# Reordered steps around batch 1's hidden tiles, scales on GpSimd, and the split rest of down(2) inside the last gate/up

## The chip, the core and the metric

The kernel runs on one core of a Trainium2 chip. The metric is device time in microseconds (us), the median of several runs. One launch computes the whole block below; the host only lays the arrays out.

## The reference

Four batches (b = 0 to 3) of 256 time steps with 256 channels. A two-sided recurrence along time, a quotient, a gate, and then a feed-forward block that is added to x:

```python
decay = exp(-exp(w)) * (0.5 + 0.5 * sigmoid(sum(time_emb)))
ek, ekv = exp(min(k, 30)), exp(min(k, 30)) * v          # v is k here
a = a * decay + ekv_t ; b = b * decay + ek_t            # scanned forward and backward over time
euk = exp(min(u + k, 30))
num = nf + nb - ekv + euk * v
den = df + db - ek + euk
y   = sigmoid(x) * (num / max(den, 1e-8)) * (0.8 + 0.2 * tf)
g, u = (y @ gate_w.T) * gate_s, (y @ up_w.T) * up_s     # 704 inner channels
out = x + ((silu(g) * u) @ down_w.T) * down_s
```

The gate, up and down weights hold only -1, 0 and 1.

## The kernel before, in words

Channels lie on the 128 partitions, so each batch is two column blocks (HC = 2) of 256 time steps. The 704 inner channels are six tiles, j = 0 to 5, the last with 64 rows for gate and 64 for up. Each engine has its own instruction list, written out by hand and kept in order; semaphores tie the lists together. No scheduler moves anything.

For each batch b:

- **ScalarE (ACT)** makes ek and euk by exponentials (`exp_k`, `exp_uk`), the decay rows (`decays`), 1/den as exp(-ln(den)) (`reciprocals`, `reciprocals_last`), the SiLU of every gate tile (`silu`, line 326), and scales the finished down product of batches 0 and 1 (`scale_down`). It swaps function tables between the exp/ln work and the SiLUs.
- **VectorE (DVE)** clamps k (`clamp`, line 411: the tile kc), runs the forward and the backward scan (`forward`, line 430, and `backward`, line 439), forms den (`den_sum`, 454), num (`num_sum`, 460), the gated numerator, and then the quotient in two parts, y_hi (479) and y_lo (487) with prod (482) and rest (485) between them. It makes every hidden tile hdn (`hidden`, 497). For batches 2 and 3 it also makes the small remainders h_lo (506) and the remainder of tile 5 (512), and it makes the results of batches 2 and 3 (`result`, 518).
- **GpSimd (POOL)** makes, for batches 2 and 3, the products ek*k (`weigh_values`, 209), the capped euk (229), euk*k (234) and the gating (`gated`, 220). It issues the stores of batches 0 and 1 (225), and rounds tiles 0 to 3 of batch 3's hidden tensor into h_hi (254).
- **TensorE (PE)** multiplies gate and up once with y_hi and once with y_lo (`gate_up`, 627; for batch 3 `gate_up_last`, 656 for y_hi and 663 for y_lo). The down product takes float32 operands for batches 0, 1 and tiles 0 to 3 of batch 2 (`down_whole`, 644). Tiles 4 and 5 of batch 2 and all of batch 3 go as h_hi plus h_lo with fast operands (`down_part`, 678).

The order on TensorE near the end is: gate/up(2); down(2) tiles 0 to 3; gate/up(3) with y_hi; gate/up(3) with y_lo; the split tiles 4 and 5 of down(2), six matmuls; down(3), all tiles split. On VectorE the order around batch 1's hidden tiles is: backward(2), den(2), num(2), six hidden tiles of batch 1, forward(3), the quotient of batch 2, backward(3). On GpSimd, for b = 3, it is: gating of batch 2, `weigh_values(3)`, cap, product, store.

hidden(b, j) needs the SiLU of that tile. forward(3) needs `weigh_values(3)`, and y_hi(2) needs the gating of batch 2. The first down(1) matmul needs hidden(1, 0), and gate/up(2) needs y_hi(2). The last stage runs from y_lo's matmuls over SiLU, hidden, h_hi and h_lo to the last down matmuls and `result(3)`, and then to the last store.

Of the kernel before, what the change touches and what calls it, by code (L numbers as in the profile page):

```python
# [9 lines left out]
P = 128  # L10
# [27 lines left out]
LO_PARTS = {2: ((WHOLE, NF),), 3: ((0, 3), (3, NF))}  # L38


def build(nc, x_in, k_in, chan_in, wgu_in, wd_in, out):
# [5 lines left out]
    with ExitStack() as ctx:  # L47
# [77 lines left out]
        csum_s = sem("cond_summed")  # L125
        scal_a, scal_v = sem("scalar_on_act"), sem("scalar_on_dve")
# [28 lines left out]
        def wait_lead(engine, b, j):  # L155

            if b == B - 1 and j < ON_POOL:
                engine.wait_ge(hhi_p, j + 1)
            else:
                engine.wait_ge(hhi_a, NJ - WHOLE + j - ON_POOL + 1 if b == B - 1 else j - WHOLE + 1)  # L160

        def col(c, n=1):
            return chan[:, c:c + n]
# [36 lines left out]
        def _(pool):  # L200
# [6 lines left out]
            def weigh_values(b):  # L207
                pool.wait_ge(ek_s, HC * (b + 1))
                nc.gpsimd.tensor_tensor(ek[:, b, :, 1, 0:T], ek[:, b, :, 0, 0:T], k[:, b],  # L209
                                        ALU.mult).then_inc(ekv_s, 1)  # L210
# [31 lines left out]
            for b in range(1, B):  # L242
                row_ends(b)
            for b in range(2, B):
                pool.wait_ge(sg_s, NJ * (b - 2) + 1)
                if b == 3:
                    gated(2)
                weigh_values(b)
                bonuses(b)
                result(b - 2)  # L250
            gated(B - 1)
            for j in range(ON_POOL):
                pool.wait_ge(hdn_s, NJ * (B - 1) + j + 1)
                nc.gpsimd.tensor_scalar(h_hi[:, SPLIT.index(B - 1), j], hdn[:, (B - 1) % 2, j], 1.0, 1.0, ALU.mult,  # L254
                                        ALU.mult).then_inc(hhi_p, 1)

        @block.scalar
        def _(act):
# [118 lines left out]
            for b in range(1, B):  # L377
                for j in range(NJ):
                    silu(b - 1, j)
                if b == 1:  # L380
                    tanhs(1)
                if b + 1 < B:
                    tanhs(b + 1)
                act.preload_act_table_set("natural_log_exp_and_others")  # L384
                if b < B - 1:
                    reciprocals(b)
                else:
                    reciprocals_last()
                if b + 1 < B:
                    gate(b + 1)  # L390
                if b == 1:
                    exp_k(3)
                    exp_uk(3)
                    decays(3)
                if b < B - 1:
                    scale_down(b - 1)
                act.preload_act_table_set("silu_and_others")  # L397
# [10 lines left out]
        def _(dve):  # L408
# [12 lines left out]
            def forward(b, n=0):  # L421
                if b == 0:
                    dve.wait_ge(ekv_s, n + 1)
                    dve.wait_ge(dk1_s if n == 1 else dk0_s, 1)
                else:
                    dve.wait_ge(ekv_s, HC + b)
                    dve.wait_ge(dk_s, b)
                    dve.wait_ge(ends_s, b)
                c0, c1 = scans(b)[n]
                nc.vector.tensor_tensor_scan(flat(fwd, b % 2, c0, c1), dk[:, b, c0 * ROW:c1 * ROW],  # L430
                                             flat(ek, b, c0, c1), 0.0, ALU.mult, ALU.add).then_inc(fwd_s, 1)
# [39 lines left out]
            def quotient_parts(b):  # L471
# [5 lines left out]
                for c0, c1 in ((0, 1), (1, HC)) if b == B - 1 else ((0, HC),):  # L477
                    dve.wait_ge(rec_s, b + 1 + c0)
                    nc.vector.scalar_tensor_tensor(y_hi[:, p, c0:c1], of[:, c0:c1], REC_CAP, bonus[:, p, c0:c1],  # L479
                                                   ALU.min, ALU.mult).then_inc(yhi_s, 1)  # L480
                dve.wait_ge(yhi_s, b + (HC if b == B - 1 else 1))
# [18 lines left out]
            def hidden_rest(b, n):  # L500
                j0, j1 = LO_PARTS[b][n]
                i = SPLIT.index(b)
                if b == B - 1 and n == 1:
                    dve.wait_ge(hhi_p, ON_POOL)
# [24 lines left out]
            for c in range(HC):  # L529
# [12 lines left out]
                else:  # L542
# [16 lines left out]
            nc.vector.tensor_scalar(tf[:, 1], tf[:, 0], 0.05, 0.45, ALU.mult, ALU.add).then_inc(scal_v, 1)  # L559
            bonuses(1)  # L560
            dve.wait_ge(scal_v, 2)
            nc.vector.tensor_tensor(gu_scale[:, :, :], col(C_GS, 2 * NJ).unsqueeze(1).broadcast_to([P, B, 2 * NJ]),
                                    tf[:, 1].unsqueeze(2).broadcast_to([P, B, 2 * NJ]), ALU.mult).then_inc(gscale_s, 1)
            clamp(3)
            for b in range(1, B):
# [9 lines left out]
                elif b == 2:  # L575
                    den_sum(2)
                    num_sum(2)
                    for j in range(NJ):
                        hidden(1, j)
# [11 lines left out]
            tail_rest(B - 2)  # L591
            for j in range(NJ):
# [5 lines left out]
            result(B - 2)  # L598
# [3 lines left out]
        def _(pe):  # L602
# [47 lines left out]
            def gate_up_last(w_gu, as_read):  # L650
                for c in range(HC):
                    pe.wait_ge(yhi_s, B + c)
                    for j in range(NJ):
                        pe.wait_ge(hdn_s, NJ * (B - 2) + j + 1)
                        for s in range(2 if j < NF else 1):
                            nc.tensor.matmul(gu[j][:, s], w_gu[:, c, 2 * j + s], as_read(y_hi[:, (B - 1) % 2, c]),  # L656
                                             start=s == 0 and c == 0, stop=False)
                pe.wait_ge(ylo_s, B)
# [9 lines left out]
            def program(w_gu, w_dn, as_read):  # L668
# [17 lines left out]
                gate_up_last(w_gu, as_read)  # L686
# [5 lines left out]
                for c in range(HC):  # L692
                    pe.wait_ge(hdn_s, NJ * (B - 1) + c + 1)
                    for j in range(3):
                        down_part(h_hi, B - 1, j, c, start=j == 0)
                for c in range(HC):
                    for j in range(3):
                        down_part(h_lo, B - 1, j, c)
# [88 lines left out]
```

## Time and profile before

| | us |
|---|---|
| median of 3 runs (68.18 to 68.71) | 68.66 |
| the profiled execution, its own time | 68.78 |
| its span in the profile | 66.9 |

The span is what the profile shows from the first to the last event; 1.9 us of that execution lie around it. In rows of a timeline the first number is the start and the second the duration of the group, both in us; "x6" says how many instructions the row holds, and brackets tell how long the engine was idle before and what ended that. An instruction of VectorE can start a little before its predecessor's recorded end, so the step from one start to the next is what an instruction costs its engine.

### The profile page before, as it was taken

Reading aid. Unit: us, or ns where it says so; the run is one execution under the profiler, and the core shown is the slowest. Engines: PE = TensorE matmul, PEld = TensorE weight load, DVE = VectorE, ACT = ScalarE, POOL = GpSimd, SP = SyncE. Lnnn points to the kernel's source line nnn. Section 1 sums busy time; section 2 is a strip of 40 time slices with the busy share of each in tenths; the row PEclk is TensorE's granted clock in tenths of the full one; section 3 lists DMA queues with packets and bytes.
Section 4 is the critical chain, followed back from the end, with each engine's and each line's share of the span. In section 5 each row is a group of like instructions: output and inputs, shape, how many; then the busy total and the mean of one; then the engine's idle time right before and its main releaser. Section 6 shows DMA issues by size and latency. Waiting matters only on the chain.

```text
span 66.9 us, 905 instructions
## 1 busy us (share of the span) xinstructions
PE 44.2 (66%) x284; PEld 38.7 (58%) x284; DVE 55.8 (83%) x87; ACT 49.9 (75%) x90; POOL 21.9 (33%) x28
## 2 busy tenths in 40 slices
PE   0030000009996499997999499999999899998300
PEld 0020000007695499875999388599988599986100
DVE  0028999999999999999999999999996896999700
ACT  3448579999999999999999997093999945932000
POOL 3002000015000039599033599997007000860000
PEclk9999999999999999999999999999999999999998
DMA  0699999999889951000004700000920000000242
GB/s 0 192 168 204 417 406 420 420 316 359 239 126 277 421 239 43 0 0 0 5 0 38 113 21 0 0 0 0 121 36 0 0 0 0 10 0 0 82 162 79
DMA packets 3030, 8.22 MB, mean 123 GB/s; under 512 B 464, under 2 KB 720, under 8 KB 3024
## 3 DMA queue, kind: packets, MB, share of 16 engines
q1 hardware_dynamic: 2448, 7.47, 34.4%
q0 software_dynamic: 288, 0.52, 6.2%
q10 hardware_dynamic: 288, 0.14, 0.7%
q8 instruction: 4, 0.07, 0.4%
q14 instruction: 2, 0.02, 0.1%
HBM read 4.86 MB, written 1.57 MB: 96 GB/s over the span
## 4 chain that ended last, share of the span: by engine, by line
DVE 38%; PE 21%; ACT 19%; issue 8%; DMA 5%; POOL 2%; DVEq 1%
PE dn L644 8%; DVE fwd L430 8%; PE gu L627 8%; DVE ek L439 7%; DVE hdn L497 6%; DMA chan<-chan_in 5%; PE gu L656 4%; ACT wjunk L342 4%; DVE h_lo L506 2%; DVE bonus L460 2%; ACT L384 2%; ACT L362 2%; DVE res L518 2%; POOL h_hi L254 2%; DVE y_hi L479 2%
## 5 line engine op out<-in xcount | busy, mean ns | idle before, releaser
L644 PE MATMUL dn<-hdn,wd 128*128 128x256 f32 (+1 forms) x64 | 14.8, 383 | 1.0 <-DVE hdn L497 1.0
L644 PEld LDWEIGHTS dn<-hdn,wd 128*128 128x128 f32 (+1 forms) x64 | 11.7, 189 | 3.2 <-issue 1.8
L326 ACT ACTIVATE sg<-gu,gu_scale 128x256 f32<-128x256 f32 (+1 forms) x24 | 10.1, 474 | 2.7 <-PE gu L663 1.6
L497 DVE SCALAR_TENSOR_TENSOR hdn<-gu,gu_scale,sg 128x256 f32<-128x256 f32 (+1 forms) x24 | 10.5, 477 | 0.7 <-ACT sg L326 0.6
L610 PE MATMUL gu<-y_hi,wgu 128*128 128x256 f32 x8 | 3.8, 620 | 10.3 <-DVE y_hi L479 10.3
L439 DVE TENSOR_TENSOR_SCAN ek<-dk,fwd 128x1028 f32<-128x1028 f32 (+1 forms) x5 | 9.7, 1937 | 0.0
L430 DVE TENSOR_TENSOR_SCAN fwd<-dk,ek 128x1028 f32<-128x1028 f32 (+1 forms) x5 | 9.3, 1869 | 0.2
L610 PEld LDWEIGHTS gu<-y_hi,wgu 128*128 128x128 f32 x8 | 2.3, 318 | 10.8 <-issue 10.4
L627 PE MATMUL gu<-y_hi,wgu_hi 128*128 128x256 f32 x62 | 8.1, 285 | 0.4 <-DVE y_hi L479 0.4
L627 PE MATMUL gu<-y_lo,wgu_hi 128*128 128x256 f32 x66 | 8.3, 281 | 0.0
L627 PEld LDWEIGHTS gu<-y_hi,wgu_hi 128*128 128x128 f32 x62 | 7.5, 188 | 1.2 <-DVE y_hi L479 0.8
L627 PEld LDWEIGHTS gu<-y_lo,wgu_hi 128*128 128x128 f32 x66 | 7.9, 188 | 0.0
L229 POOL TENSOR_SCALAR euk<-euk 128x512 f32<-128x512 f32 x2 | 5.9, 2954 | 0.2
L209 POOL TENSOR_TENSOR ek<-ek,k 128x512 f32<-128x512 f32 x2 | 2.4, 1189 | 8.5 <-ACT sg L326 8.5
L234 POOL TENSOR_TENSOR bonus<-euk,k 128x512 f32<-128x512 f32 x2 | 4.7, 2352 | 0.9 <-DVE bonus L467 0.8
L220 POOL TENSOR_TENSOR bonus<-bonus,th 128x512 f32<-128x512 f32 x2 | 2.5, 1268 | 5.6 <-DVE bonus L460 3.8
L254 POOL TENSOR_SCALAR h_hi<-hdn 128x256 fp32r<-128x256 f32 x4 | 2.4, 605 | 5.8 <-DVE hdn L497 5.6
L384 ACT ACT_TABLE_LOAD x3 | 3.8, 1283 | 0.1
L397 ACT ACT_TABLE_LOAD x3 | 3.8, 1283 | 0.1
L527 DVE TENSOR_SCALAR kc<-k 128x256 f32<-128x256 f32 x2 | 0.5, 290 | 4.0 <-DMA k<-k_in 4.0
L274 ACT ACTIVATE euk<-k,chan 128x256 f32<-128x256 f32 x8 | 3.6, 496 | 0.0
L722 PE MATMUL dn<-chan,ones 64*128 64x4 f32 x2 | 0.6, 346 | 4.3 <-DMA chan<-chan_in 4.3
(76 smaller groups left out, 85.3 us busy)
## 6 DMA issues: line engine op xcount, KB each, us to landing
wgu<-wgu_in SPq DMA_DIRECT2D x2, 704.0 KB, 8.1
wgu_hi<-wgu SPq DMA_DIRECT2D x2, 704.0 KB, 4.8
k<-k_in SPq DMA_DIRECT2D x4, 256.0 KB, 6.1
x<-x_in SPq DMA_DIRECT2D x4, 256.0 KB, 8.7
wd<-wd_in SPq DMA_DIRECT2D x1, 768.0 KB, 6.5
wd_hi<-wd SPq DMA_DIRECT2D x1, 768.0 KB, 7.8
out<-x_in SPq DMA_DIRECT2D x1, 512.0 KB, 9.1
out<-down_scaled POOLq DMA_DIRECT2D x2, 256.0 KB, 4.4
```

Source lines behind the costliest of these rows:

```text
L229: nc.gpsimd.tensor_scalar(euk[:, b], euk[:, b], EXP_CAP, EXP_CAP, ALU.min, ALU.min).then_inc(cap_s, 1)
L234: nc.gpsimd.tensor_tensor(bonus[:, b % 2], euk[:, b], k[:, b], ALU.mult).then_inc(bonus_s, 1)
L254: nc.gpsimd.tensor_scalar(h_hi[:, SPLIT.index(B - 1), j], hdn[:, (B - 1) % 2, j], 1.0, 1.0, ALU.mult, ALU.mult).then_inc(hhi_p, 1)
L326: nc.scalar.activation(sg[0:rows, j], gu[j][0:rows, 0], ACT.Silu, scale=gu_scale[0:rows, b, j:j + 1]).then_inc(sg_s, 1)
L384: act.preload_act_table_set("natural_log_exp_and_others")
L397: act.preload_act_table_set("silu_and_others")
L430: nc.vector.tensor_tensor_scan(flat(fwd, b % 2, c0, c1), dk[:, b, c0 * ROW:c1 * ROW], flat(ek, b, c0, c1), 0.0, ALU.mult, ALU.add).then_in ...
L439: nc.vector.tensor_tensor_scan(flat(ek, b, c0, c1)[:, ::-1], dk[:, b, 1 + c0 * ROW:1 + c1 * ROW][:, ::-1], flat(fwd, b % 2, c0, c1)[:, ::- ...
L497: nc.vector.scalar_tensor_tensor(hdn[0:rows, b % 2, j], up, gu_scale[r0:P, b, NJ + j:NJ + j + 1], sg[0:rows, j], ALU.mult, ALU.mult).then_ ...
L610: nc.tensor.matmul(gu[0][:, s], wgu[:, c, s], y_hi[:, 0, c].bitcast(F32), start=s == 0 and c == 0, stop=False)
L627: last = nc.tensor.matmul(gu[j][:, s], w_gu[:, c, 2 * j + s], as_read(part[:, b % 2, c]), start=first and s == 0 and c == 0, stop=final an ...
L644: last = nc.tensor.matmul(dn[:, c], wd[0:rows, j, c * P:(c + 1) * P], hdn[0:rows, b % 2, j], start=j == 0 and c == 0, stop=j == NF and c = ...
```

## The change

Five edits to the hand-written order.

1. VectorE does hidden tiles 0 to 2 of batch 1 before num(2), and tiles 3 to 5 after it. On GpSimd `weigh_values(3)` goes ahead of the gating of batch 2.
2. `clamp(3)` moves from before backward(1) to between y_hi(1) and prod(1). On ScalarE `exp_k(3)`, which reads it, moves behind `exp_uk(3)`, `decays(3)` and `scale_down(0)`.
3. The two small operations that make gu_scale, the scales of SiLU and hidden, move from VectorE to GpSimd, behind the row ends. They wait for rest(0).
4. In down(3), tile 0 is multiplied in float32 from hdn itself; it needs no h_hi and no h_lo. GpSimd rounds tiles 1 to 3 only, and the first h_lo of batch 3 spans two tiles instead of three.
5. The six split matmuls of down(2) move from behind gate/up(3)'s y_lo part to between its y_hi and y_lo parts. `result(2)` on VectorE moves from the very end to before batch 3's hidden tiles.

```diff
-LO_PARTS = {2: ((WHOLE, NF),), 3: ((0, 3), (3, NF))}
+WHOLE_LAST = 1
+LO_PARTS = {2: ((WHOLE, NF),), 3: ((1, 3), (3, NF))}
...
             for b in range(1, B):
                 row_ends(b)
+
+            pool.wait_ge(scal_a, 3)
+            pool.wait_ge(rest_s, 1)
+            nc.gpsimd.tensor_scalar(tf[:, 1], tf[:, 0], 0.05, 0.45, ALU.mult, ALU.add).then_inc(scal_p, 1)
+            pool.wait_ge(chan_s, 16)
+            pool.wait_ge(scal_p, 1)
+            nc.gpsimd.tensor_tensor(gu_scale[:, :, :], col(C_GS, 2 * NJ).unsqueeze(1).broadcast_to([P, B, 2 * NJ]),
+                                    tf[:, 1].unsqueeze(2).broadcast_to([P, B, 2 * NJ]), ALU.mult).then_inc(gscale_s, 1)
             for b in range(2, B):
                 pool.wait_ge(sg_s, NJ * (b - 2) + 1)
+                weigh_values(b)
                 if b == 3:
                     gated(2)
-                weigh_values(b)
                 bonuses(b)
                 result(b - 2)
             gated(B - 1)
-            for j in range(ON_POOL):
+            for j in range(WHOLE_LAST, ON_POOL):
...
                 if b == 1:
-                    exp_k(3)
                     exp_uk(3)
                     decays(3)
                 if b < B - 1:
                     scale_down(b - 1)
+                if b == 1:
+                    exp_k(3)
...
                     nc.vector.scalar_tensor_tensor(y_hi[:, p, c0:c1], of[:, c0:c1], REC_CAP, bonus[:, p, c0:c1],
                                                    ALU.min, ALU.mult).then_inc(yhi_s, 1)
+                if b == 1:
+                    clamp(3)
...
             forward(1)
-            nc.vector.tensor_scalar(tf[:, 1], tf[:, 0], 0.05, 0.45, ALU.mult, ALU.add).then_inc(scal_v, 1)
             bonuses(1)
-            dve.wait_ge(scal_v, 2)
-            nc.vector.tensor_tensor(gu_scale[:, :, :], col(C_GS, 2 * NJ).unsqueeze(1).broadcast_to([P, B, 2 * NJ]),
-                                    tf[:, 1].unsqueeze(2).broadcast_to([P, B, 2 * NJ]), ALU.mult).then_inc(gscale_s, 1)
-            clamp(3)
...
                     den_sum(2)
+                    for j in range(3):
+                        hidden(1, j)
                     num_sum(2)
-                    for j in range(NJ):
+                    for j in range(3, NJ):
                         hidden(1, j)
                     forward(3)
...
             tail_rest(B - 2)
+            result(B - 2)
             for j in range(NJ):
                 hidden(B - 1, j)
...
-            result(B - 2)
             result(B - 1)
...
-                gate_up_last(w_gu, as_read)
+                leading_last(w_gu, as_read)
                 for part, tiles in ((h_hi, range(WHOLE, NF)), (h_lo, range(WHOLE, NF)), (h_hi, (NF,))):
...
                 last.then_inc(dn_s, 1)
...
+                rests_last(w_gu, as_read)
+
+                for j in range(WHOLE_LAST):
+                    for c in range(HC):
+                        pe.wait_ge(hdn_s, NJ * (B - 1) + max(j, c) + 1)
+                        nc.tensor.matmul(down_bank(B - 1, c), wd[:, j, c * P:(c + 1) * P], hdn[:, (B - 1) % 2, j],
+                                         start=j == 0, stop=False)
+                for part in (h_hi, h_lo):
+                    for c in range(HC):
+                        for j in range(WHOLE_LAST, 3):
+                            down_part(part, B - 1, j, c)
```

`leading_last` and `rests_last` are the two halves of the former `gate_up_last`: the matmuls with y_hi, and those with y_lo.

On VectorE, from y_hi(1) to forward(3), this stood before (kc is the clamped k, den and "bonus<-bonus,ek" are den(2) and num(2), hdn the hidden tiles of batch 1):

```order
L479 SCALAR_TENSOR_TENSOR y_hi<-rec,bonus 128x512
L482 SCALAR_TENSOR_TENSOR prod<-den,y_hi 128x512
L485 TENSOR_TENSOR rest<-bonus,prod 128x512
L487 SCALAR_TENSOR_TENSOR y_lo<-rec,rest 128x512
L439 SCALAR_TENSOR_TENSOR ek<-dk,fwd 128x1028
L454 SCALAR_TENSOR_TENSOR den<-euk,ek 128x512
L460 TENSOR_TENSOR bonus<-bonus,ek 128x512
L497 SCALAR_TENSOR_TENSOR hdn<-gu,gu_scale,sg 128x256 x5
L497 SCALAR_TENSOR_TENSOR hdn<-gu,gu_scale,sg 64x256
L430 SCALAR_TENSOR_TENSOR fwd<-dk,ek 128x1028
```

and this stands there now:

```order
L495 SCALAR_TENSOR_TENSOR y_hi<-rec,bonus 128x512
L424 TENSOR_SCALAR kc<-k 128x512
L500 SCALAR_TENSOR_TENSOR prod<-den,y_hi 128x512
L503 TENSOR_TENSOR rest<-bonus,prod 128x512
L505 SCALAR_TENSOR_TENSOR y_lo<-rec,rest 128x512
L455 SCALAR_TENSOR_TENSOR ek<-dk,fwd 128x1028
L470 SCALAR_TENSOR_TENSOR den<-euk,ek 128x512
L515 SCALAR_TENSOR_TENSOR hdn<-gu,gu_scale,sg 128x256 x3
L476 TENSOR_TENSOR bonus<-bonus,ek 128x512
L515 SCALAR_TENSOR_TENSOR hdn<-gu,gu_scale,sg 128x256 x2
L515 SCALAR_TENSOR_TENSOR hdn<-gu,gu_scale,sg 64x256
L446 SCALAR_TENSOR_TENSOR fwd<-dk,ek 128x1028
```

The clamp came in behind y_hi(1), and num(2) went down behind three hidden tiles.

On GpSimd, from the last product of batch 2 on, this stood before ("bonus<-bonus,th" is the gating of batch 2, "ek<-ek,k" is `weigh_values(3)`):

```order
L234 TENSOR_TENSOR bonus<-euk,k 128x512
L225 DMA out<-down_scaled 128x512
L220 TENSOR_TENSOR bonus<-bonus,th 128x512
L209 TENSOR_TENSOR ek<-ek,k 128x2x256
L229 TENSOR_SCALAR euk<-euk 128x512
```

and this stands there now:

```order
L238 TENSOR_TENSOR bonus<-euk,k 128x512
L229 DMA out<-down_scaled 128x512
L213 TENSOR_TENSOR ek<-ek,k 128x2x256
L224 TENSOR_TENSOR bonus<-bonus,th 128x512
L233 TENSOR_SCALAR euk<-euk 128x512
```

`weigh_values(3)` no longer stands behind the gating, which needs num(2).

On TensorE, in the last gate/up, this stood before (the matmuls into dn are the split rest of down(2), those from y_lo the second half of gate/up(3)):

```order
L656 MATMUL gu<-y_hi,wgu_hi 128x256 [waits hidden_ready]
L663 MATMUL gu<-y_lo,wgu_hi 128x256 [waits y_lo_ready]
L663 MATMUL gu<-y_lo,wgu_hi 128x256 x21
L678 MATMUL dn<-h_hi,wd_hi 128x256 [waits h_hi_ready_on_scalar] x2
L678 MATMUL dn<-h_lo,wd_hi 128x256 [waits h_lo_ready,h_hi_ready_on_scalar] x2
L678 MATMUL dn<-h_hi,wd_hi 128x256 [waits h_tail_lo_ready,h_hi_ready_on_scalar] x2
L678 MATMUL gu<-h_hi,wd_hi 128x256 [waits h_hi_ready_on_gpsimd,hidden_ready]
```

and this stands there now:

```order
L671 MATMUL gu<-y_hi,wgu_hi 128x256 [waits hidden_ready]
L695 MATMUL dn<-h_hi,wd_hi 128x256 [waits h_hi_ready_on_scalar] x2
L695 MATMUL dn<-h_lo,wd_hi 128x256 [waits h_lo_ready,h_hi_ready_on_scalar] x2
L695 MATMUL dn<-h_hi,wd_hi 128x256 [waits h_tail_lo_ready,h_hi_ready_on_scalar] x2
L680 MATMUL gu<-y_lo,wgu_hi 128x256 [waits y_lo_ready]
L680 MATMUL gu<-y_lo,wgu_hi 128x256 x21
L714 MATMUL gu<-hdn,wd 128x256 [waits hidden_ready] x2
L695 MATMUL gu<-h_hi,wd_hi 128x256 [waits h_hi_ready_on_gpsimd] x4
```

The six matmuls into dn, with their three kinds of waits, now stand ahead of the y_lo matmuls, and the first tile of down(3) is a float32 pair.

## Rows read from the trace of the kernel before

**Rows 1.** The chain that ended last, pieces in order of time: start, us, what.
```profile
37.86 5.61 PE dn L644 x24
...
52.10 0.43 DVE y_hi L479
...
52.58 2.84 PE gu L656 x22
...
58.38 0.96 DVE h_lo L506
```

**Rows 2.** Timeline of VectorE, 21 to 28 us.
```profile
21.22 0.42 DVE L411 TENSOR_SCALAR kc<-k 128x512 f32<-128x512 f32 x1
21.55 2.29 DVE L439 TENSOR_TENSOR_SCAN ek<-dk,fwd 128x1028 f32<-128x1028 f32 x1
...
24.49 2.58 DVE L497 SCALAR_TENSOR_TENSOR hdn<-gu,gu_scale,sg 128x256 f32<-128x256 f32 x6
```

**Rows 3.** Timeline of ScalarE: the SiLUs of batches 0 and 1.
```profile
23.96 2.43 ACT L326 ACTIVATE sg<-gu,gu_scale 128x256 f32<-128x256 f32 x6
...
35.30 2.27 ACT L326 ACTIVATE sg<-gu,gu_scale 128x256 f32<-128x256 f32 x6
```

**Rows 4.** Timeline of VectorE, 31 to 48 us.
```profile
31.48 0.86 DVE L482 SCALAR_TENSOR_TENSOR prod<-den,y_hi 128x512 f32<-128x512 f32 x1
...
33.71 2.29 DVE L439 TENSOR_TENSOR_SCAN ek<-dk,fwd 128x1028 f32<-128x1028 f32 x1
...
36.64 0.68 DVE L460 TENSOR_TENSOR bonus<-bonus,ek 128x512 f32<-128x512 f32 x1
37.24 2.56 DVE L497 SCALAR_TENSOR_TENSOR hdn<-gu,gu_scale,sg 128x256 f32<-128x256 f32 x6
39.91 2.30 DVE L430 TENSOR_TENSOR_SCAN fwd<-dk,ek 128x1028 f32<-128x1028 f32 x1
42.24 0.69 DVE L479 SCALAR_TENSOR_TENSOR y_hi<-rec,bonus 128x512 fp32r<-128x512 f32 x1
...
45.02 2.66 DVE L439 TENSOR_TENSOR_SCAN ek<-dk,fwd 128x1028 f32<-128x1028 f32 x1
```

**Rows 5.** Timeline of GpSimd, 24 to 46 us.
```profile
24.52 1.20 POOL L209 TENSOR_TENSOR ek<-ek,k 128x512 f32<-128x512 f32 x1 [8.46 <-ACT sg L326]
...
28.60 3.19 POOL L234 TENSOR_TENSOR bonus<-euk,k 128x512 f32<-128x512 f32 x1 [0.85 <-DVE bonus L467]
...
38.70 1.18 POOL L209 TENSOR_TENSOR ek<-ek,k 128x512 f32<-128x512 f32 x1
...
44.02 1.51 POOL L234 TENSOR_TENSOR bonus<-euk,k 128x512 f32<-128x512 f32 x1
```

**Rows 6.** Timeline of TensorE: the first half of gate/up(2).
```profile
43.40 2.84 PE L627 MATMUL gu<-y_hi,wgu_hi 128*128 128x256 f32 x22
```

**Rows 7.** Timeline of VectorE, 55 to 63 us.
```profile
55.41 0.42 DVE L512 TENSOR_TENSOR h_hi<-hdn,h_hi 64x256 fp32r<-64x256 f32 x1
...
60.29 0.69 DVE L506 TENSOR_TENSOR h_lo<-hdn,h_hi 128x512 fp32r<-128x512 f32 x1
61.01 0.42 DVE L512 TENSOR_TENSOR h_hi<-hdn,h_hi 64x256 fp32r<-64x256 f32 x1
...
62.26 0.86 DVE L518 SCALAR_TENSOR_TENSOR res<-gu,chan,x 128x256 f32<-128x256 f32 x2
```

**Rows 8.** Timeline of TensorE, 55 to 62.4 us, in pieces.
```profile
55.26 2.73 PE L663 MATMUL gu<-y_lo,wgu_hi 128*128 128x256 f32 x22
...
61.13 0.47 PE L678 MATMUL gu<-h_lo,wd_hi 128*128 128x256 f32 x2 [0.23 <-DVE h_lo L506]
61.58 0.35 PE L678 MATMUL gu<-h_hi,wd_hi 128*128 128x256 f32 x1
...
62.10 0.28 PE L678 MATMUL gu<-h_hi,wd_hi 128*128 128x256 f32 x1
```

**Rows 9.** The page, part 6: size and time to landing of a store.
```profile
out<-res ACTq DMA_DIRECT2D x1, 128.0 KB, 3.3
```

More of the change, by code:

```diff
@@ L125, in build @@
         csum_s = sem("cond_summed")
+        ekv_p = sem("ekv_ready_on_gpsimd")
+        scal_p = sem("scalar_on_gpsimd")
         scal_a, scal_v = sem("scalar_on_act"), sem("scalar_on_dve")
@@ L157, in wait_lead @@
             if b == B - 1 and j < ON_POOL:
-                engine.wait_ge(hhi_p, j + 1)
+                engine.wait_ge(hhi_p, j - WHOLE_LAST + 1)
             else:
@@ L209, in weigh_values @@
                 nc.gpsimd.tensor_tensor(ek[:, b, :, 1, 0:T], ek[:, b, :, 0, 0:T], k[:, b],
-                                        ALU.mult).then_inc(ekv_s, 1)
+                                        ALU.mult).then_inc(ekv_p, 1)
             def row_ends(b):
@@ L425, in forward @@
                 else:
-                    dve.wait_ge(ekv_s, HC + b)
+                    if b == 1:
+                        dve.wait_ge(ekv_s, HC + 1)
+                    else:
+                        dve.wait_ge(ekv_p, b - 1)
                     dve.wait_ge(dk_s, b)
@@ L480, in quotient_parts @@
                                                    ALU.min, ALU.mult).then_inc(yhi_s, 1)
+                if b == 1:
+                    clamp(3)
                 dve.wait_ge(yhi_s, b + (HC if b == B - 1 else 1))
@@ L503, in hidden_rest @@
                 if b == B - 1 and n == 1:
-                    dve.wait_ge(hhi_p, ON_POOL)
+                    dve.wait_ge(hhi_p, ON_POOL - WHOLE_LAST)
                 wait_lead(dve, b, j1 - 1)
@@ L647, in down_whole, with leading_last @@
                     last.then_inc(dn_s, 1)
-            def gate_up_last(w_gu, as_read):
+            def leading_last(w_gu, as_read):
                 for c in range(HC):
@@ L657, in gate_up_last, with rests_last @@
                                              start=s == 0 and c == 0, stop=False)
+            def rests_last(w_gu, as_read):
                 pe.wait_ge(ylo_s, B)
@@ L691, in program @@
                 last.then_inc(dn_s, 1)
[L692 to L698, printed above, removed]
+                rests_last(w_gu, as_read)
[8 more added lines that the diff above has]
+                            down_part(part, B - 1, j, c)
                 for j in range(3, NF):
```

## The prediction

> **What bounds the kernel now.** I read the chain of waits first, then the timelines of the four engines around each edit. The chain shows which engine hands over to which [rows 1]. Around batch 1's hidden tiles it leaves VectorE and goes to TensorE, whose down(1) runs from 37.86 for 5.61 us, and from there through gate/up(2). In the last part it goes y_hi(3) on VectorE (52.10), gate/up(3) on TensorE (52.58), and then to and fro between the engines until h_lo and the results on VectorE. So two places count: when hidden(1, 0) lets down(1) start, and how long the last stage takes from y_hi(3) to the last result. Elsewhere an edit counts only if it delays what feeds these two.
>
> **Scales to GpSimd, clamp(3) out of its place: nothing gained there.** VectorE's step for the clamp is 0.33 us (21.22 to 21.55) [rows 2], and the two scale operations beside it are smaller. With all three gone, backward(1) and den(1) come about half a microsecond earlier. But the next instructions are batch 0's hidden tiles. The first starts at 24.49, and ScalarE's first SiLU, which it needs, starts only at 23.96 and ends about 0.5 later [rows 2, 3]. VectorE now waits there for what it saved. What covers the moved scale operations is GpSimd's idle time: 8.46 us empty before 24.52 [rows 5], and the SiLU that reads the scales starts at 23.96. If that cover failed, the SiLUs would slip with them; I take zero.
>
> **clamp(3) behind y_hi(1): +0.33.** From 24.49 on VectorE has no slack up to hidden(1, 0), so the clamp's step of 0.33 comes back here. The lower bound is 0.16. Prod(1) now takes 0.86 where y_hi(2), an operation of the same shape, takes 0.69 [rows 4]; the clamp could run in those 0.17 if it is not itself held off. GpSimd's product from 28.60 ends at 31.79 and is what lies beside it [rows 5]. I take 0.33, because the clamp would start before prod did and meet the same product. ScalarE's reordering costs nothing: the same instructions run ahead of the same SiLUs at 35.30 [rows 3].
>
> **Three hidden tiles before num(2): -0.60, of which 0.19 arrives.** The step of num(2) is 37.24 - 36.64 = 0.60 [rows 4]. Without it, and with the clamp, hidden(1, 0) and down(1) come 0.60 - 0.33 = 0.27 earlier. Tile 3 is later, but down(1) takes 5.61 / 6 = 0.93 per tile [rows 1] against a hidden tile's 0.43 (2.56 for six), so TensorE never catches up with it. Gate/up(2), at 43.40 before [rows 6], could start at 43.13. Now y_hi(2) is late: it ended at 42.24 + 0.69 = 42.93, and gate/up(3) shows TensorE starting 0.05 after such an end (52.53 to 52.58 [rows 1]), so 42.98. It moves by +0.33 for the clamp. It gains about 0.10, since forward(3) started at 39.91, behind weigh_values(3) that ended at 39.88, while the hidden tiles had ended at 39.80 [rows 4, 5]; that product now comes earlier. So y_hi(2) lets TensorE start at 42.98 + 0.33 - 0.10 = 43.21, and 43.40 - 43.21 = **0.19 us** is the gain that is handed on through SiLU(2) and the last reciprocal to y_hi(3).
>
> Forward(3) could also meet the gating of batch 2, which now starts behind num(2). Backward(3) met a GpSimd product and took 2.66 instead of the 2.29 of backward(2) [rows 4]: +0.37 is the upper bound. By the steps above the gating ends near the start of forward(3), so I take zero. Backward(3)'s own hold is there now and stays.
>
> **The split rest inside the last gate/up: +0.96.** Six matmuls at 0.12 each ((2.73 - 0.28) / 21 [rows 8]) are 0.70, the lower bound. But the last pair waits for VectorE's remainder of tile 5, which ends at 55.41 + 0.42 = 55.83 [rows 7]. The same hand-over at the end of the kernel took 0.15 (61.01 + 0.42 = 61.43 to 61.58 [rows 7, 8]). So the pair starts at 55.98 and y_lo's matmuls at 55.98 + 0.24 = 56.22 instead of 55.26 [rows 8]. Everything behind them (SiLU, hidden, rounding on GpSimd) follows y_lo's first result, and moves by 0.96. result(2) now lies on VectorE before batch 3's hidden tiles: it takes about 0.86, as the pair of result(3) does [rows 7], begins when the sixth matmul ends near 56.4, and ends by 57.3, just as hidden(3, 0) becomes due; its cover is about 0.1, and beyond that it would cost its excess.
>
> **Given back at the end: -0.52.** The first h_lo of batch 3 takes 0.69 for two tiles instead of 0.96 for three [rows 1, 7]: -0.27. The last result could have started when TensorE ended at 62.10 + 0.28 = 62.38, plus 0.05; it started at about 62.26 + 0.43 = 62.69, since the results of batch 2 stood ahead [rows 7, 8]: -0.26, say 0.25. The float32 tile costs TensorE 0.93 in place of four matmuls of 0.12, some 0.45 more, in a stretch where it waits 0.23 for h_lo and would wait longer now [rows 8]: nothing, or at worst those 0.45. The last store took 3.3 us to land [rows 9], at 128 KB, and the store of batch 2 no longer runs beside it: zero taken, since nothing here shows what company costs.
>
> **Sum.** -0.19 + 0.96 - 0.27 - 0.25 = +0.25 us on the profiled execution's own 68.78 (span 66.9, and 1.9 around it), so 69.03. The median of the runs is 68.66, 0.12 below that execution, so I forecast 68.9. The measurement tells about 1% (0.69 us) from no change; this is within it.
>
> **Rivals.**
>
> *GpSimd takes the memory access ahead of den(2): slower.* weigh_values(3) now waits only for the first SiLU of batch 1, which starts at 35.30 and is usable about 0.5 later [rows 3]. It therefore comes up near 35.8, while backward(2) runs (to 36.00 before, 36.33 with the clamp) [rows 4]. The trace shows that the two engines exclude one another: GpSimd's product started at 28.60, beside a scan, took 3.19 instead of 1.2, and backward(3), started beside the product that ran from 44.02 to 45.53, took 0.37 more [rows 4, 5]. It held that scan to 45.39, about 0.14 before its own end. If the waiting product gets in between backward(2) and den(2), den(2) is held for 1.18 - 0.14 = 1.0 us, and hidden(1, 0), down(1) and y_hi(2) with it: y_hi(2) lets TensorE start at 44.21, 0.81 after 43.40. With the tail's +0.44 that is +1.25, so 69.9. It decides as soon as GpSimd is let in at that gap. Against it: den(2) stands ready at once behind the scan, and no row shows who goes first when both wait.
>
> The Trainium skill, SBUF — State Buffer, section "Who interferes with whom", says that a VectorE instruction with two SBUF inputs and a GpSimd instruction that reads SBUF share one read interface, and that whichever issues first keeps it for its whole instruction. By that rule the product, issued before den(2), goes first and this rival holds. The trace agrees with the exclusion (the 0.37 above); the order at that gap no run here shows.
>
> *The last stage is not paced by y_lo's first result: faster.* If TensorE's total work set its end, moving six matmuls forward would cost nothing and the tail would only give back: -0.19 - 0.27 - 0.25 = -0.71, so 67.9. Against it speaks that TensorE waits for VectorE's h_lo at 61.13 [rows 8].
>
> *The first edit gives nothing.* If forward(3) loses the upper bound of 0.37 to the gating, y_hi(2) is 0.18 later than before: +0.18 + 0.44 = +0.62, so 69.3.
>
> **How the numbers follow.** Forecast 0.47 (own range 68.4 to 69.3), GpSimd ahead of den(2) 0.30, faster tail 0.12, first edit lost 0.11. Faster by over 1% is the faster tail, 0.12. Slower by over 1% is GpSimd's case but for a small part, and the upper ends of forecast and third rival, together 0.32. The rest, 0.56, is within 1%. The range runs from 68.2, which leaves most of the faster tail out, to 70.0, which takes in the slower case.
>
> **What would show it.** Right: hidden(0, 0) still near 24.5, with VectorE idle before it; clamp step and prod(1) later by 0.2 to 0.35; down(1) earlier by about 0.3, gate/up(2) by about 0.2; the y_lo matmuls of gate/up(3) about 3.6 us behind the first y_hi matmul instead of 2.7; the last result directly behind the last matmul. Wrong: a den(2) of 1.5 us or more (the slower rival), a forward(3) clearly over 2.3 us (the third), or a split rest that delays y_lo's matmuls by less than 0.7.

## The result and the profile after

The changed kernel takes 69.34 us (median of 4 runs, 69.08 to 69.68) beside 68.47 us for the kernel before, run beside it four times: ratio 1.0118, 95% interval 1.0071 to 1.0166, about 0.8 us slower. The forecast was 68.9 with a range of 68.2 to 70.0. The time lies in that range only because the range takes in the slower rival; the forecast's own case ended at 69.3. The profiled execution took 69.08 us, its span 67.3. Medians here and below are of all executions, while ratios leave out the slow ones, over 1.5% above their kernel's fastest; one profile below, that of the hidden tiles alone (70.50 us), is of such an execution.

Start with VectorE's timeline, from batch 0's hidden tiles to y_hi(2) (start, duration, engine, line, operation):

```profile
24.53 2.61 DVE L515 SCALAR_TENSOR_TENSOR hdn<-gu,gu_scale,sg 128x256 f32<-128x256 f32 x6 [0.42 <-ACT sg L338]
...
31.44 0.71 DVE L424 TENSOR_SCALAR kc<-k 128x512 f32<-128x512 f32 x1
32.07 0.68 DVE L500 SCALAR_TENSOR_TENSOR prod<-den,y_hi 128x512 f32<-128x512 f32 x1
...
36.44 1.50 DVE L470 SCALAR_TENSOR_TENSOR den<-euk,ek 128x512 f32<-128x512 f32 x1
37.86 1.25 DVE L515 SCALAR_TENSOR_TENSOR hdn<-gu,gu_scale,sg 128x256 f32<-128x256 f32 x3
...
41.06 2.30 DVE L446 TENSOR_TENSOR_SCAN fwd<-dk,ek 128x1028 f32<-128x1028 f32 x1
43.39 0.69 DVE L495 SCALAR_TENSOR_TENSOR y_hi<-rec,bonus 128x512 fp32r<-128x512 f32 x1
```

and GpSimd's timeline beside it:

```profile
28.67 3.19 POOL L238 TENSOR_TENSOR bonus<-euk,k 128x512 f32<-128x512 f32 x1 [0.87 <-DVE bonus L483]
...
35.94 1.45 POOL L213 TENSOR_TENSOR ek<-ek,k 128x512 f32<-128x512 f32 x1 [1.00 <-ACT sg L338]
```

Three things are to be seen. First, hidden(0, 0) begins at 24.53 as it did at 24.49 [rows 2], after 0.42 us of waiting for the SiLU: what VectorE saved ahead of it went into that wait. Second, the clamp takes 0.71 us where it took 0.42 [rows 2], and prod(1) follows at 32.07. GpSimd's product ends at 28.67 + 3.19 = 31.86, and the clamp is done one normal duration after 31.73. Third, and largest, den(2) takes 1.50 us. GpSimd's weigh_values(3) came up at 35.94, while backward(2) still ran, and ended at 37.39. If den(2) works for its usual 0.69, it began in earnest at 36.44 + 0.81 = 37.25, 0.14 before the end of that product. The held clamp shows the same distance: 31.86 - 31.73 = 0.13. (A hold is here the time that an instruction takes beyond its usual one, while another engine's instruction still runs.)

TensorE, from down(1) to the second half of gate/up(3):

```profile
38.48 5.61 PE L659 MATMUL dn<-hdn,wd 128*128 128x256 f32 x24 [1.39 <-DVE hdn L515]
44.13 2.84 PE L642 MATMUL gu<-y_hi,wgu_hi 128*128 128x256 f32 x22
...
53.32 2.84 PE L671 MATMUL gu<-y_hi,wgu_hi 128*128 128x256 f32 x22 [0.27 <-DVE y_hi L495]
56.00 0.39 PE L695 MATMUL dn<-h_hi,wd_hi 128*128 128x256 f32 x2
56.26 0.48 PE L695 MATMUL dn<-h_lo,wd_hi 128*128 128x256 f32 x2
56.71 0.48 PE L695 MATMUL dn<-h_hi,wd_hi 128*128 128x256 f32 x2
57.03 2.73 PE L680 MATMUL gu<-y_lo,wgu_hi 128*128 128x256 f32 x22
```

Gate/up(2) starts at 44.13 instead of 43.40 [rows 6]. Down(1) starts at 38.48 instead of 37.86 [rows 1], 0.62 later where 0.3 earlier was expected. The loss is handed on: gate/up(3) starts 0.74 later than at 52.58 [rows 1]. From there to y_lo's matmuls it is 57.03 - 53.32 = 3.71 us, where it was 2.68 [rows 1, 8]: the split rest costs 1.03.

The end on VectorE, and then the three stores of results (size, us from issue to landing):

```profile
56.15 0.42 DVE L530 TENSOR_TENSOR h_hi<-hdn,h_hi 64x256 fp32r<-64x256 f32 x1
57.23 0.88 DVE L536 SCALAR_TENSOR_TENSOR res<-dn,chan,x 128x256 f32<-128x256 f32 x2 [0.67 <-PE dn L695]
58.21 1.88 DVE L515 SCALAR_TENSOR_TENSOR hdn<-gu,gu_scale,sg 128x256 f32<-128x256 f32 x4
60.15 0.69 DVE L524 TENSOR_TENSOR h_lo<-hdn,h_hi 128x512 fp32r<-128x512 f32 x1
...
63.48 0.88 DVE L536 SCALAR_TENSOR_TENSOR res<-gu,chan,x 128x256 f32<-128x256 f32 x2 [0.54 <-PE gu L695]
```

```profile
out<-res SPq DMA_DIRECT2D x1, 256.0 KB, 2.4
out<-res SPq DMA_DIRECT2D x1, 128.0 KB, 2.1
out<-res ACTq DMA_DIRECT2D x1, 128.0 KB, 2.4
```

result(2) fits in front of hidden(3, 0) with 0.1 to spare, the first h_lo is the short one, and the last result waits for TensorE alone. It ends at 63.48 + 0.88 = 64.36, which is 1.24 later than 62.26 + 0.86 = 63.12 [rows 7]. Yet the span is only 0.4 longer: the last store lands 2.4 us after its issue, and not 3.3 [rows 9].

### The profile page after: what moved, and what is told of

Read it like the earlier page. It is cut to its first block, busy times and chain, and to the rows that moved or that the text cites. A ratio compares the mean times of both kernels' runs of the same rounds, so it can differ in the third digit from the quotient of the medians.

```text
span 67.3 us, 905 instructions
## 1 busy us (share of the span) xinstructions
PE 45.1 (67%) x284; PEld 39.4 (59%) x284; DVE 56.5 (84%) x85; ACT 50.0 (74%) x90; POOL 22.0 (33%) x29
## 4 chain that ended last, share of the span: by engine, by line
ACT 29%; DVE 26%; PE 24%; issue 9%; DMA 5%; POOL 1%; DVEq 1%
PE dn L659 8%; PE gu L642 8%; DVE hdn L515 7%; ACT wjunk L354 6%; DMA chan<-chan_in 5%; DVE fwd L446 5%; PE gu L671 4%; DVE ek L455 3%; ACT dk L298 3%; ACT ek L281 3%; ACT sg L338 2%; DVE h_lo L524 2%; ACT L396 2%; ACT L388 2%; ACT L374 2%
## 5 line engine op out<-in xcount | busy, mean ns | idle before, releaser
L266 POOL TENSOR_SCALAR h_hi<-hdn 128x256 fp32r<-128x256 f32 x3 | 1.8, 583 | 6.8 <-DVE hdn L515 6.7
L470 DVE SCALAR_TENSOR_TENSOR den<-euk,ek 128x512 f32<-128x512 f32 x4 | 3.6, 890 | 0.1
L349 ACT ACTIVATE down_scaled<-dn,chan 128x256 f32<-128x256 f32 x4 | 1.7, 465 | 2.6 <-PE dn L659 2.6
```

## The experiments

Theory 1: GpSimd's early product goes ahead of den(2) and holds it; the clamp costs its own time; the split rest delays the last stage by about one microsecond, and the stores give part of it back. Rivals are named with each run. Ratios are to the kernel before, with 95% intervals, and the differences in us behind a ratio are worked out from the ratios. A trace can run a few tenths of a us later than another as a whole; where two are compared, that offset, read from the start of forward(2) on VectorE (28.43 before, 28.50 after), is given beside them.

**Let den(2) go first.** One wait added to the changed kernel, on GpSimd:

```diff
                 pool.wait_ge(sg_s, NJ * (b - 2) + 1)
+                if b == 3:
+                    pool.wait_ge(den_s, b)
                 weigh_values(b)
```

> The changed kernel, with one wait more: GpSimd starts weigh_values(3) only when den(2) is done. Theory 1 (the waiting product gets the memory access between backward(2) and den(2) and holds den(2) for 0.81 us): den(2) back from 1.50 to about 0.69 us, down(1), gate/up(2) and y_hi(3) 0.75 to 0.85 earlier than in the changed kernel (down(1) near 37.7 instead of 38.48, gate/up(2) near 43.3), the time 0.8 below the changed kernel, so about 68.5 where the kernel before gives 68.5: ratio 0.998 to 1.003. Rival (den(2) is slow for a reason of its own, such as its wait for the capped euk): den(2) stays near 1.5 and the ratio near 1.012. A second rival: the later product now meets num(2) (two inputs from the same memory), num(2) takes 0.9 or more instead of 0.68 and forward(3) waits for the product; then only half of the 0.8 comes back, ratio near 1.006.

Measured: 68.68 us, ratio 1.0006 (0.9979 to 1.0033). Rows of this kernel's VectorE, GpSimd and TensorE timelines:

```profile
36.66 0.69 DVE L472 SCALAR_TENSOR_TENSOR den<-euk,ek 128x512 f32<-128x512 f32 x1
...
38.44 0.78 DVE L478 TENSOR_TENSOR bonus<-bonus,ek 128x512 f32<-128x512 f32 x1
```

```profile
37.50 1.18 POOL L213 TENSOR_TENSOR ek<-ek,k 128x512 f32<-128x512 f32 x1 [2.34 <-DVE den L472]
```

```profile
43.64 2.83 PE L644 MATMUL gu<-y_hi,wgu_hi 128*128 128x256 f32 x22
```

den(2) is back to 0.69, and 1.0118 - 1.0006 = 0.011, or 0.77 us, comes back. The second rival is there in small: num(2) begins at 38.44 while the product runs to 38.68, and takes 0.10 more than its 0.68, to 0.14 before the product's end. The wait buys back a time as large as the whole slowdown, but no gain is left over.

**The moved line alone.** The same question from the other side, in the kernel before:

```diff
+                weigh_values(b)
                 if b == 3:
                     gated(2)
-                weigh_values(b)
```

> The kernel before with one line moved: on GpSimd weigh_values(3) ahead of the gating of batch 2, all else as before. Theory (an early GpSimd product that comes up during backward(2) is let in ahead of den(2)): GpSimd's product starts near 35.9, den(2) takes 1.5 us or more instead of 0.69, hidden(1, 0), down(1) and gate/up(2) are 0.8 later, ratio 1.010 to 1.013. Rival (the hold needs the other edits, such as the later clamp that shifts backward(2)): den(2) stays at 0.69, forward(3) starts 0.1 sooner, ratio 0.998 to 1.001.

Measured: 69.73 us, ratio 1.0113 (1.0056 to 1.0169). VectorE and GpSimd:

```profile
36.18 1.58 DVE L454 SCALAR_TENSOR_TENSOR den<-euk,ek 128x512 f32<-128x512 f32 x1
```

```profile
36.02 1.19 POOL L209 TENSOR_TENSOR ek<-ek,k 128x512 f32<-128x512 f32 x1 [0.19 <-ACT sg L326]
```

One line gives the whole hold: den(2) takes 0.89 more, and is held up to 37.07; the product ends at 37.21, again 0.14 later. The rival that needs the later clamp falls.

**The hidden tiles alone.** The other half of the first edit in the kernel before:

```diff
                     den_sum(2)
+                    for j in range(3):
+                        hidden(1, j)
                     num_sum(2)
-                    for j in range(NJ):
+                    for j in range(3, NJ):
                         hidden(1, j)
```

> The kernel before with the other half of the first edit alone: three hidden tiles of batch 1 before num(2), GpSimd's order as before (gating, then weigh_values(3)). Theory: den(2) 0.69, down(1) 0.6 earlier, but num(2) ends 1.2 later, so the gating ends near 40.0 and weigh_values(3) near 41.2; forward(3) waits for it, 1.3 later than before, y_hi(2) ends near 44.3 and gate/up(2) starts 0.9 later than before: ratio 1.010 to 1.014. Rival (forward(3) has that much slack): gate/up(2) 0.4 to 0.6 earlier, ratio 0.992 to 0.995.

Measured: 69.56 us, ratio 1.0099 (1.0061 to 1.0138). VectorE's forward(3) and TensorE's down(1):

```profile
41.11 2.30 DVE L430 TENSOR_TENSOR_SCAN fwd<-dk,ek 128x1028 f32<-128x1028 f32 x1 [1.28 <-POOL ek L209]
```

```profile
37.29 5.61 PE L646 MATMUL dn<-hdn,wd 128*128 128x256 f32 x24 [0.36 <-DVE hdn L497]
...
44.19 4.39 PE L629 MATMUL gu<-y_hi,wgu_hi 128*128 128x256 f32 x22 [1.28 <-DVE y_hi L479]
```

down(1) is 0.57 earlier, as priced, but forward(3) waits 1.28 us for GpSimd's product, and gate/up(2) starts 0.79 later than at 43.40 [rows 6]. So either half of the first edit loses 0.7 to 0.8 us by itself. No run has the two together, with den(2) ahead of the product, in the kernel before; what the pair brings can be read from the kernel with both repairs below.

**The clamp back at its old place.** In the changed kernel:

```diff
             bonuses(1)
+            clamp(3)
             for b in range(1, B):
...
-                if b == 1:
-                    clamp(3)
```

> The changed kernel with clamp(3) back at its old place before backward(1) (ScalarE's order as changed). Theory (the clamp behind y_hi(1) costs VectorE its own 0.33 us, partly by being held until GpSimd's product ends): prod(1) starts near 31.55 instead of 32.07 and takes 0.86 again, backward(2) starts 0.34 earlier, and so does everything behind it; den(2) is still held, since GpSimd still arrives during backward(2). Time 0.3 to 0.35 below the changed kernel: ratio to the kernel before about 1.007 to 1.008. Rival (the clamp's cost is hidden because GpSimd's product holds VectorE either way): no change, ratio 1.012. Hidden(0, 0) stays at 24.5 in both.

Measured: 69.00 us, ratio 1.0053 (1.0032 to 1.0075). VectorE:

```profile
31.70 0.86 DVE L498 SCALAR_TENSOR_TENSOR prod<-den,y_hi 128x512 f32<-128x512 f32 x1
...
36.25 1.56 DVE L470 SCALAR_TENSOR_TENSOR den<-euk,ek 128x512 f32<-128x512 f32 x1
```

Prod(1) takes up the hold that the clamp had met, and the rest is saved; den(2) is held as before. The ratios give 0.45 us and the medians 0.34, as the timelines do; but the intervals of the two kernels overlap a little. With the first repair in place the pair is cleaner.

**Both repairs of the first part.** The two diffs above together.

> The changed kernel with both repairs of the first part: GpSimd starts weigh_values(3) only behind den(2), and clamp(3) stands at its old place. Theory (the two costs add): den(2) 0.69 us, prod(1) 0.86 us and 0.3 earlier, gate/up(2) 0.35 to 0.45 earlier than in the kernel before, ratio 0.994 to 0.997. Rival (without the clamp's delay another thing is late, such as the SiLU of batch 1 or the product for forward(3)): no better than the first repair alone, ratio 1.000.

Measured: 68.30 us, ratio 0.9951 (0.9923 to 0.9978). Against the first repair alone that is 0.0055 or 0.38 us for the clamp; the costs add, and the kernel now beats the one before. TensorE's gate/up(2):

```profile
43.05 2.83 PE L643 MATMUL gu<-y_hi,wgu_hi 128*128 128x256 f32 x22
```

That is 0.35 earlier than at 43.40 [rows 6], in a trace that runs 0.04 later: with den(2) ahead of the product and the clamp out of the way, the first edit pays.

**All three stores at the end.** In the changed kernel the store of batch 2 waits for the first result of batch 3:

```diff
-            sp.wait_ge(res_s, HC)
+            sp.wait_ge(res_s, HC + 1)
             sp.dma_start(out[:, B - 2], res[:, B % 2]).then_inc(out_s, 16)
```

> The changed kernel, but the store of batch 2's result waits until the first result of batch 3 is there, so that all three stores leave together at the end as in the kernel before; nothing else moves. Theory (the company of the 256 KB store delays the last 128 KB store: landing 3.2 to 3.3 us before, about 2.1 in the changed kernel): landing of the last stores back to 3.2 or more, span 0.8 to 1.1 longer, ratio to the kernel before 1.024 to 1.028. Rival (the stores' company costs nothing, and the last stage ended earlier for another reason): ratio stays near 1.012.

Measured: 69.82 us, ratio 1.0187 (1.0153 to 1.0220). SyncE's timeline, and the stores:

```profile
63.91 0.35 SPq L195 DMA_DIRECT2D out<-res  x1
64.31 1.46 SPq L197 DMA_DIRECT2D out<-res  x1
```

```profile
out<-res ACTq DMA_DIRECT2D x1, 128.0 KB, 2.7
out<-res SPq DMA_DIRECT2D x1, 128.0 KB, 3.2
```

Nothing but the store moved, and it costs 69.82 - 69.34 = 0.48 us, with intervals that overlap a little. The issue of the second store keeps its queue for 1.46 us instead of 0.34, and it lands after 3.2 us instead of 2.1; ScalarE's store, on a queue of its own, lands after 2.7 instead of 2.4. The direction of the theory holds; the size is half of what was expected. How much of it is the shared queue and how much the bytes under way, no run here separates.

**The fifth edit alone,** in the kernel before: the six matmuls between the halves of gate/up(3), and result(2) before batch 3's hidden tiles.

```diff
                 last.then_inc(dn_s, 1)
+                rests_last(w_gu, as_read)
...
             tail_rest(B - 2)
+            result(B - 2)
...
-            result(B - 2)
             result(B - 1)
```

> The kernel before with the fifth edit alone: the six split matmuls of down(2) between the two halves of gate/up(3), result(2) before batch 3's hidden tiles. Theory: y_lo's matmuls come 3.6 to 3.7 us behind the first y_hi matmul instead of 2.7 (+1.0), the last result starts right behind the last matmul (-0.25), so the last result ends about 0.75 later, and the stores of the last batch land about 0.85 to 1.1 sooner without the 256 KB one beside them: in sum -0.3 to 0.0, ratio 0.995 to 1.000. Rival (the last stage's delay counts in full and the stores give nothing back): +0.75, ratio 1.011. Second rival (the insertion costs only the 0.7 us of the six matmuls): -0.6 to -0.3, ratio 0.991 to 0.995.

Measured: 69.06 us, ratio 1.0062 (1.0033 to 1.0092), between theory and rival; the second rival, a gain, falls. TensorE and the last result on VectorE:

```profile
52.57 2.84 PE L656 MATMUL gu<-y_hi,wgu_hi 128*128 128x256 f32 x22 [0.32 <-DVE y_hi L479]
...
56.28 2.73 PE L665 MATMUL gu<-y_lo,wgu_hi 128*128 128x256 f32 x22
```

```profile
62.99 0.88 DVE L518 SCALAR_TENSOR_TENSOR res<-gu,chan,x 128x256 f32<-128x256 f32 x2 [0.54 <-PE gu L680]
```

The stage is as priced: 3.71 us to y_lo's matmuls, and the last result 63.87 - 63.12 = 0.75 later. The timed loss is 0.43, so the stores gave back 0.32, though the two profiles' landings (2.4 and 3.3) would say 0.9. How far one execution's landing stands for the others is not settled here: where all stores of results leave at the end, those of 128 KB took 2.6 to 3.3 us, and 2.0 to 2.7 where the store of 256 KB had left some 6 us earlier.

**The fifth edit undone** in the changed kernel, the reverse of that diff.

> The changed kernel with the fifth edit alone undone: the split rest of down(2) again behind gate/up(3)'s y_lo part, result(2) again at the very end. Theory (the edit delays the last stage by about 1.0 us, gives 0.25 back at the last result and about 0.9 at the last stores): y_lo's matmuls 2.7 us behind the first y_hi matmul instead of 3.7; the last store issued about 0.75 earlier, but landing 3.2 to 3.3 us after its issue instead of 2.4; in sum 0.0 to 0.2 slower than the changed kernel, ratio to the kernel before 1.011 to 1.015. Rival (the fifth edit is a net loss, as the kernel before with this edit alone came out 0.4 us slower): 0.3 to 0.5 faster than the changed kernel, ratio 1.004 to 1.008. Den(2) stays at 1.5 us in both.

Measured: 69.16 us, ratio 1.0084 (1.0056 to 1.0112), by the ratios 0.23 us below the changed kernel, with overlapping intervals: inconclusive alone, but on the side of the rival. Its last stage shows the short h_lo by itself, since TensorE's order there is again that of the kernel before:

```profile
53.31 2.83 PE L671 MATMUL gu<-y_hi,wgu_hi 128*128 128x256 f32 x22 [0.26 <-DVE y_hi L495]
```

```profile
62.72 0.86 DVE L536 SCALAR_TENSOR_TENSOR res<-gu,chan,x 128x256 f32<-128x256 f32 x2
```

From the start of gate/up(3) to the end of the last result it is 63.58 - 53.31 = 10.27 us, where it was 63.12 - 52.58 = 10.54 [rows 1, 7]: 0.27 less.

**Batch 2's result by ScalarE and an accumulating store,** in the kernel before, to take both VectorE's results and the large store off the end (the early copy of x into the output then covers batch 2 too):

```diff
                 silu(B - 1, j)
+            scale_down(B - 2)
...
                                         ALU.mult).then_inc(hhi_p, 1)
+            result(B - 2)
```

> The kernel before with only the way of batch 2's result changed: ScalarE scales down(2) behind its last SiLU, and GpSimd adds it to x in the output with an accumulating store, as batches 0 and 1 do; the order on TensorE stays as before, VectorE has only result(3) left at the end, and the two last stores are of 128 KB each. Theory (the company of the 256 KB store costs about 0.9 us and the results of batch 2 before those of batch 3 about 0.25): last result right behind the last matmul, landing about 2.4 us, in sum 0.8 to 1.1 faster, ratio 0.984 to 0.989. Rival (the accumulating store is itself company, or lands last): landing stays above 3 us or the end is the accumulating store's, ratio 0.996 to 1.004.

Measured: 69.25 us, ratio 1.0102 (1.0080 to 1.0125). A miss in the wrong direction. The last result on VectorE, and the last store on ScalarE's queue:

```profile
62.19 0.88 DVE L517 SCALAR_TENSOR_TENSOR res<-gu,chan,x 128x256 f32<-128x256 f32 x2 [0.54 <-PE gu L676]
```

```profile
out<-res ACTq DMA_DIRECT2D x1, 128.0 KB, 3.9
```

The last result ends 0.23 earlier, as expected (63.07 instead of 63.12, in a trace that runs 0.18 later). But the last store lands after 3.9 us instead of 3.3: the accumulating store is worse company than the plain one, as the rival had it. The time lies above the rival's range too, and of the 0.70 lost these rows show about 0.4; the rest stays open. The kernel with this, both repairs, and the old order on TensorE was run beside it.

> All together: the changed kernel with weigh_values(3) behind den(2), clamp(3) at its old place, the order on TensorE of the kernel before at the end, and batch 2's result by ScalarE and an accumulating store. If the costs and gains add: gate/up(2) 0.35 earlier, first h_lo of batch 3 shorter (0.27), last result directly behind the last matmul (0.25), last stores 0.9 sooner; 1.5 to 1.8 us below the kernel before, ratio 0.974 to 0.979. If the accumulating store lands last, the end is its landing, and the ratio is 0.985 or more.

Measured: 68.69 us, ratio 1.0004 (0.9980 to 1.0028). The gains of the first part are all spent on that store, beside which the last one lands after 4.2 us:

```profile
out<-res ACTq DMA_DIRECT2D x1, 128.0 KB, 4.2
```

**Three repairs:** den(2) ahead of the product, the clamp at its old place, the fifth edit undone.

> The changed kernel with three repairs: weigh_values(3) behind den(2), clamp(3) at its old place, and the fifth edit undone. If the fifth edit is a net loss of 0.2 to 0.4 us, as the two runs on it say: 0.2 to 0.4 below the kernel with the first two repairs (which stood at 0.995 of the kernel before): ratio 0.989 to 0.992. If the fifth edit is neutral: 0.994 to 0.996.

Measured: 68.07 us, ratio 0.9911 (0.9881 to 0.9942). TensorE's gate/up(2):

```profile
43.19 2.86 PE L643 MATMUL gu<-y_hi,wgu_hi 128*128 128x256 f32 x22
```

This is the fastest version here, by its ratio 0.6 us below the kernel before and 1.4 below the changed one. It differs from the kernel of the last run only in the way of batch 2's result, so the accumulating store costs 0.0093, or 0.64 us, there. Against the kernel with two repairs it is 0.0040, or 0.27 us, lower, with overlapping intervals; but with the two runs on the fifth edit above, all on the same side, that edit is a loss of 0.2 to 0.4 us. The kernel keeps the hidden tiles ahead of num(2), the scales on GpSimd and the float32 tile; the last two were not run by themselves.

**The results of batch 2 split around those of batch 3,** in that kernel:

```diff
-            result(B - 2)
-            result(B - 1)
+            result(B - 2, (0,))
+            result(B - 1)
+            result(B - 2, (1,))
```

> The same kernel as the other of this call with three repairs, but VectorE's last results in the order batch 2 first half, batch 3 first half, batch 3 second half, batch 2 second half, each stored alone with 128 KB. Theory (the result of batch 2's first half fits into VectorE's wait for the last matmuls; the last result of batch 3 then starts right behind the last matmul, 0.25 earlier; no store of 256 KB runs beside the last ones): the last result of all ends no later than before, and the last store lands 2.1 to 2.5 us after its issue instead of 2.7 to 3.3: 0.5 to 0.9 below that kernel, ratio to the kernel before 0.978 to 0.984. Rival (the landing time is set by the bytes in flight, not by the store of 256 KB): 0 to 0.2 below it.

Measured: 68.55 us, ratio 0.9961 (0.9923 to 1.0000), by the ratio 0.34 us slower than without it, with intervals that overlap a little. The four stores of 128 KB:

```profile
out<-res SPq DMA_DIRECT2D x3, 128.0 KB, 3.0
out<-res ACTq DMA_DIRECT2D x1, 128.0 KB, 3.1
```

They land no sooner than the three did (2.6 to 2.9 us in the kernel without the split). The theory that the 256 KB store is what harms falls: in both cuts the stores that leave together land late.

## Why the prediction came out as it did

*Scales and clamp out of their places, nothing gained ahead of hidden(0, 0)*: right, 24.53, with 0.42 of waiting. ScalarE's reordering cost nothing either, as said: the SiLUs of batch 1 start at 35.38 instead of 35.30 [rows 3], about the 0.07 by which this trace runs later.

*Clamp, +0.33*: right. It came to 0.34 in the timeline (rest(1) at 32.78 instead of 32.37, less 0.07 by which this trace runs later) and 0.38 in the cleaner timed pair.

*Three hidden tiles before num(2), 0.19 of 0.60 arrives*: this is where the forecast failed. It took den(2) as undisturbed, since it stands ready at once behind the scan, and gave the other case 0.30. The prediction's own sign of being wrong appeared, a den(2) of 1.5 us. In all five kernels where the product came up during backward(2), it went ahead of den(2), which took 1.50 to 1.58: the product's record began 0.2 to 0.5 us before den(2), and the hold ended about 0.14 before the product's recorded end. In three of them the product waited for the scan, by its 1.45 us or more instead of 1.18; in the other two (the moved line alone, the clamp back) it took its usual time and still came first. The Trainium skill, SBUF — State Buffer, section "Who interferes with whom", says that whichever of the two instructions issues first keeps the shared port. All five traces agree with it. The rival's price was 1.0 for the hold and 0.81 at gate/up(2). The hold was 0.81 in the changed kernel and 0.89 alone, since the product did not begin at the scan's recorded end but some 0.1 to 0.2 before it (with its usual 1.18 it began at 37.39 - 1.18 = 36.21, and the scan's record ended at 36.41); at gate/up(2) the loss was 0.73 with 0.07 of offset. Even without the hold the 0.19 was too much: with den(2) put first, gate/up(2) started at 43.64 in a trace that runs 0.28 later, 0.04 better than before, as num(2) met the product by 0.10. Forward(3) took 2.30 as before, so the gating held nothing. The third rival's 69.3 lies nearest to what was measured, but by luck: what it priced did not happen.

*Split rest, +0.96*: 1.03, the term 0.07 too small. TensorE's last pair waited for VectorE's remainder, as said (56.71, after a remainder that ended at 56.57), and took 0.32 for two instead of 0.24.

*Given back at the end, -0.52*: the short h_lo and the last result came as priced: from the start of gate/up(3) to the end of the last result it is 11.04 us after and 10.54 before, +0.50 where the terms give +0.44, and +0.51 with the 1.03. The float32 tile cost nothing there: TensorE still waited 0.39 for h_lo, 0.23 before [rows 8]. But "zero taken" for the last store was a miss. The company of the other stores cost 0.48 when put back, and 0.32 was given back with the edit alone.

So the sum: forecast +0.25, plus 0.77 for the hold, minus 0.3 to 0.5 for the stores, plus 0.2 for the two small misses (0.15 at gate/up(2), 0.07 at the rest), is +0.7 to +0.9; measured +0.8. That the forecast missed by no more than about half a microsecond is luck: a hold of 0.8 that its own case left out was partly paid back by stores that it had put at nothing. The slower rival was the right mechanism at den(2), and its 69.9 was too late by about what the stores gave back.

## What to carry to other kernels

Before an instruction is moved earlier on GpSimd, look at what VectorE runs when it comes up: a product of two tensors that came up during a scan went ahead of VectorE's next instruction in all five kernels here, and one more wait on a semaphore put it behind. Where an edit has two halves, price each alone and with what it waits for; here each half lost, and the pair gained only with the order at one gap set right. And count the last stores as a stage of their own: issued close together, those of 128 KB took 2.6 to 3.3 us to land here, and 2.0 to 2.7 otherwise.

## What the runs showed of the hardware

The hold between VectorE and GpSimd ends 0.13 to 0.14 us before the recorded end of GpSimd's product in every case read here (clamp, den(2) twice, num(2)).

In the profile of the kernel with the hidden tiles alone, TensorE waited 1.28 us for y_hi(2), and the granted clock fell just behind that wait. The stretches of that trace around gate/up(2) (from:to and length, then PE, PEld, DVE, ACT and POOL busy, the granted clock, with 1.00 being 2.4 GHz and 0.50 being 1.2 GHz, and the DMA's share and GB/s):

```profile
42.90:44.19 1.29, 0.01 (x2) 0.01 (x1) 1.23 (x3) 1.23 (x3) 1.29 (x1) 1.00 0.00 0
44.19:45.50 1.31, 1.31 (x7) 1.31 (x8) 1.28 (x2) 0.89 (x1) 1.23 (x2) 0.59 0.00 0
45.50:47.00 1.50, 1.50 (x9) 1.50 (x9) 1.47 (x3) 0.00 (x0) 1.50 (x2) 0.50 0.00 0
```

The first half of gate/up(2) took 4.39 us there instead of 2.84 [rows 6]. That is this one execution, 0.9 us above its kernel's median, and no part of the ratio given for it; the waits read above lie before the fall. The changed kernel's profile, where TensorE waits 1.39 us before down(1), shows the full clock behind that wait (1.00 from 38.48 to 42.00); what decides it no run here tells.
